# A recommender tower on eight cores: GpSimd gathers only, paced by VectorE's multiplies, and one-hot blocks come from VectorE and ScalarE

## The edit

GpSimd makes no blocks. It issues the 32 gathers, each once the third before it has landed; from the 13th on, a gather (number i from 0) also waits until `int((i - 12) * 1.7) + 1` set multiplies are done. VectorE now makes 32 blocks (23 before), ScalarE 22 (19 before), GpSimd none (12 before). The tables of who makes a block and when are new, and ScalarE copies a picked group to SBUF up to two blocks later.

```diff
-MAKERS = ("VLVAVVVA", "VVVVVLAV", "AVVAVVVL",
-          "VALVVVVVVL", "AAAAAAALLL", "ALLAAAALLA")
+MAKERS = ("VVAVVVAV", "VVAVAVVV", "VVAVVAVV",
+          "AVVVVVVAAV", "VVVAVAVVAV", "AAAAAAAAAA")
...
-PICKED_BY = [16, 29, 36, 36, 37, 37, 45, 46, 47, 49, 49, 54, 54, 54, 54, 54, 54, 54, 54, 54, 54, 54, 54, 54, 54]
-VECTOR_AT = [0, 0, 0, 0, 0, 0, 0, 0, 0, 0, 0, 0, 0, 0, 0, 0, 1, 1, 1, 1, 1, 1, 1]
+PICKED_BY = [16, 27, 34, 37, 37, 44, 46, 49, 49, 51, 51, 54, 54, 54, 54, 54, 54, 54, 54, 54, 54, 54, 54, 54, 54]
+VECTOR_AT = [0, 0, 0, 0, 0, 0, 0, 0, 0, 0, 0, 0, 0, 0, 0, 0, 0, 0, 0, 1, 1, 1, 1, 1, 1, 2, 2, 2, 4, 4, 4, 4]
...
+PACED_FROM = 12
+PACE = 1.7
 AHEAD = 3
-SPACED = 25
...
-            def hots(g, v):
-                n = block_no(g, v)
-                pool.wait_ge(wide_in[g], 16)
-                if n >= HOT_RING:
-                    pool.wait_ge(hot_used, n - HOT_RING + 1)
-                nc.gpsimd.tensor_scalar(hot[:, n % HOT_RING, :], wide[:, g % WIDE_RING, :], row_of(g, v, 0), None,
-                                        ALU.is_equal).then_inc(hot_pool, 1)
-
-            mine = [b for b in BLOCKS if maker(*b) == "L"]
-            pool.wait_ge(early_in, 16)
...
-                    ahead = AHEAD if i < SPACED else 1
-                    if i >= ahead:
-                        pool.wait_ge(gathered[(i - ahead) % AHEAD], 16 * landed(i - ahead, i - ahead))
+                    if i >= AHEAD:
+                        pool.wait_ge(gathered[i % AHEAD], 16 * landed(i - AHEAD, i))
+                    if i >= PACED_FROM:
+
+                        pool.wait_ge(u_ok, int((i - PACED_FROM) * PACE) + 1)
                     pool.indirect_dma_start(
                         x_rows[:, j, n, :], None, table,
                         bass.IndirectOffsetOnAxis(ap=index[:, j, n:n + 1], axis=0),
                     ).then_inc(gathered[i % AHEAD], 16)
-
-                    at, odd = divmod(TURNS * j + n - 1, 2)
-                    if odd == 0 and 0 <= at < len(mine):
-                        hots(*mine[at])
...
-                while copied < PG and block_no(g, v) >= PICK_AT[copied + 1] + 2:
+                while copied < PG and block_no(g, v) >= PICK_AT[copied + 1] + 4:
...
-                pe.wait_ge({"V": hot_dve, "A": hot_act, "L": hot_pool}[maker(g, v)], hots_made(g, v))
+                pe.wait_ge(hot_dve if maker(g, v) == "V" else hot_act, hots_made(g, v))
```

More of the change, by code:

```diff
@@ L194, in tower @@
         hot_dve, hot_square, hot_act, hot_used = sem("hot_dve"), sem("hot_square"), sem("hot_act"), sem("hot_used")
-        hot_pool = sem("hot_pool")
         warm_ok = sem("warm_ok")
```

## The computation

```python
e = jnp.stack([tbl_0[ids[:, 0]], ..., tbl_39[ids[:, 39]]], axis=1)   # 2048 x 40 x 32; tables of 1000 to 125000 rows
# all 780 pairs (i < j) of the 40 fields:
t = jnp.einsum('bpe,pef->bpf', xi, W)          # a 32x32 matrix of each pair
p = jnp.einsum('bpf,bpf->bp', t, xj)
h = p @ dense_w + dense_b                      # 780 -> 16
z = (h - mean) * rsqrt(var + 1e-3) * gamma + beta
h = concatenate([z, dense_ctx], axis=1)        # 32
h = relu(h @ W_top1 + b_top1)                  # 512
h = relu(h @ W_top2 + b_top2)                  # 256
y = h @ W_top3
```

## The kernel as it stood

| | before |
|---|---|
| time, median of 3 runs | 137.56 us (137.25 to 138.22) |
| the profiled execution | 136.93 us, span of its slowest core 135.1 us |
| spans of the eight cores | 130.5 to 135.1 us |
| PE (matmuls) busy | 107.8 us (80%) |
| DVE busy | 82.8 us (61%) |
| ACT busy | 46.7 us (35%) |
| POOL busy | 69.5 us (51%) |
| chain that ended last, largest shares | PE 39%, POOL 26%, DMA 18%, issue 11% |

### Profiler output for the unedited kernel

The page is one execution under the profiler, slowest core; times in us unless marked ns, Lnnn a source line. Parts: engine busy times, 40 slices in busy tenths (PEclk is TensorE's granted clock), DMA queues, the critical chain, the costliest instruction groups (busy, mean ns, idle before and its releaser), DMA issues.

```text
span 135.1 us, 3374 instructions; the slowest of 8 cores (130.5 to 135.1 us)
## 1 busy us (share of the span) xinstructions
PE 107.8 (80%) x1488; PEld 57.4 (42%) x1488; DVE 82.8 (61%) x86; ACT 46.7 (35%) x53; POOL 69.5 (51%) x48
## 2 busy tenths in 40 slices
PE   6403998955907999985479999999984999999692
PEld 5200452422502536532125565644543445547580
DVE  1019999798520577708606848997938669970401
ACT  3019149948407999169950011000000000002210
POOL 0519797999198968989989962343220000000000
PEclk9955589999996899999968999999997579999999
DMA  5899999999999980000000000000000000000000
GB/s 31 149 330 270 249 247 381 357 369 215 200 209 283 389 264 27 10 10 7 10 5 10 12 10 5 5 10 5 10 10 0 0 0 5 0 0 5 0 0 0
DMA packets 5846, 13.83 MB, mean 102 GB/s; under 512 B 1480, under 2 KB 2632, under 8 KB 5576
## 3 DMA queue, kind: packets, MB, share of 16 engines
q1 hardware_dynamic: 4368, 12.55, 33.5%
q0 software_dynamic: 1024, 0.53, 2.4%
q10 hardware_dynamic: 440, 0.55, 1.6%
HBM read 13.62 MB, written 0.00 MB: 101 GB/s over the span
## 4 chain that ended last, share of the span: by engine, by line
PE 39%; POOL 26%; DMA 18%; issue 11%; DVE 2%; ACT 0%; SPq 0%; POOLq 0%; DVEq 0%
POOL hot L228 17%; PE t_ps L442 12%; DMA x_rows<-in_table,index 12%; PE h_ps L491 11%; POOL x_rows L243 9%; PE picked_ps L431 8%; DMA wide<-in_pick_ids 6%; PE t_ps L565 3%; PE t_ps L446 2%; PE t_ps L528 1%; DVE u L373 1%; DVE hid L415 1%; PE t_ps L543 0%; DVE ln_rstd L411 0%; DVE hid L417 0%
## 5 line engine op out<-in xcount | busy, mean ns | idle before, releaser
L373 DVE TENSOR_TENSOR u<-t_ps,x_cols 128x1024 f32<-128x1024 f32 x50 | 58.3, 1217 | 27.6 <-PE t_ps L442 21.4
L243 POOL DMA_INDIRECT x_rows<-in_table,index x32 | 32.6, 1019 | 26.1 <-DMA x_rows<-in_table,index 14.7
L431 PE MATMUL picked_ps<-hot,tables_sb 128*32 128x256 f32 x368 | 26.3, 424 | 19.1 <-POOL hot L228 10.9
L228 POOL TENSOR_SCALAR hot<-wide,early_sb 128x1024 f32<-128x1024 int32 x12 | 36.7, 3060 | 3.5 <-DMA wide<-in_pick_ids 2.9
L442 PE MATMUL t_ps<-x_cols,w_sb 32*128 32x256 f32 x360 | 35.5, 438 | 3.2 <-DVE u L373 2.4
L442 PEld LDWEIGHTS t_ps<-x_cols,w_sb 32*128 32x128 f32 x360 | 21.8, 202 | 17.3 <-issue 10.1
L491 PE MATMUL h_ps<-u,dw 128*16 128x256 f32 x400 | 28.5, 401 | 0.0
L431 PEld LDWEIGHTS picked_ps<-hot,tables_sb 128*32 128x32 f32 x368 | 11.7, 119 | 32.3 <-POOL hot L228 14.1
L354 DVE TENSOR_SCALAR hot<-wide,early_sb 128x1024 f32<-128x1024 int32 x23 | 20.4, 962 | 5.9 <-DMA wide<-in_pick_ids 5.9
L297 ACT ACTIVATE hot<-wide,early_sb 128x1024 f32<-128x1024 int32 x19 | 21.6, 1138 | 6.9 <-DMA wide<-in_pick_ids 6.1
L300 ACT ACTIVATE hot<-hot 128x1024 f32<-128x1024 f32 x19 | 20.1, 1059 | 0.6
(11 more groups left out here) (36 smaller groups left out, 21.3 us busy)
## 6 DMA issues: line engine op xcount, KB each, us to landing
wide<-in_pick_ids SPq DMA_DIRECT2D x6, 512.0 KB, 9.3
tables_sb<-in_pick_tables SPq DMA_DIRECT2D x6, 320.0 KB
dw<-in_dense_w SPq DMA_DIRECT2D x4, 304.0 KB
w_sb<-in_w_pairs SPq DMA_DIRECT2D x1, 1216.0 KB
tables_sb<-in_pick_tables SPq DMA_DIRECT2D x4, 256.0 KB, 10.3
w_sb<-in_w_pairs SPq DMA_DIRECT2D x1, 960.0 KB
w_sb<-in_w_pairs SPq DMA_DIRECT2D x1, 704.0 KB
consts_sb<-in_consts SPq DMA_DIRECT2D x1, 562.0 KB
```

The source lines that it names most:

```text
L228: nc.gpsimd.tensor_scalar(hot[:, n % HOT_RING, :], wide[:, g % WIDE_RING, :], row_of(g, v, 0), None, ALU.is_equal).then_inc(hot_pool, 1)
L243: pool.indirect_dma_start(x_rows[:, j, n, :], None, table, bass.IndirectOffsetOnAxis(ap=index[:, j, n:n + 1], axis=0),).then_inc(gathered[ ...
L373: nc.vector.tensor_tensor(u[:, n % U_RING], t_ps[:, bank:bank + 2], x.to_broadcast([128, 2, 2, PER_CORE]), ALU.mult).then_inc(u_ok, 1)
L431: last = nc.tensor.matmul(pick_ps(g)[r * EMB:(r + 1) * EMB, :], tables_sb[:, PICK_AT[g] + v, r * EMB:(r + 1) * EMB], hot[:, ring, r * PER_ ...
```

## Timing with the edit

Change in run time: -7.1%.

| | before | after |
|---|---|---|
| time, median of 5 runs | 137.25 us (135.85 to 138.22) | 126.63 us (126.39 to 132.54) |
| ratio, with its 95% interval | 1 | 0.929 (0.924 to 0.934) |
| the profiled execution, its longest span | 136.93 us, 135.1 us | 126.63 us, 124.2 us |
| spans of the eight cores | 130.5 to 135.1 us | 119.1 to 124.2 us |
| POOL busy, DVE busy, ACT busy | 69.5, 82.8, 46.7 us | 31.6, 83.3, 52.9 us |

The prediction was 123.4 us (118 to 128.5): right in direction and within its range, 3.2 us too fast. One of the five executions after was a slow one (132.54 us, with a granted clock of 0.87 on two cores of one die), and the ratio is of fast executions alone.

A forecast was written before the change was run, and what follows sets the result against it. Makers of one-hot blocks hold TensorE until the last pick, then the run of multiplies bounds it: 135.1 - 9 - 5 = 121 us of span, plus 2.4 us to the median time, gives 123.4 us (118 to 128.5).

The forecast's parts named there:

- just not stall: Run of multiplies: last gather waits for the 33rd set multiply, the 37th needs it; at least 3.4 us against 3.1 needed.
- The gain of the last eleven duos: In the run of multiplies, eleven double pairs take about 27.5 us instead of 32.8, giving about 5 us.
- The gain ahead of them: At TensorE's picks of one-hot blocks: of 10.9 us idle for GpSimd's blocks, 9 are taken as gained.
- The price of the blocks for VectorE: Until the last block is picked: nine of GpSimd's blocks cost VectorE 9 x 0.75 = 6.8 us more.
- The way to a slower end: Run of multiplies: paced gathers landing some 10 us after issue stall three groups, about 141 us; chance of slower 0.02.
- the 14 that the prediction put together: Whole kernel: 9 us gained at the picks and about 5 us in the run of multiplies.

## Review

### Why the prediction came out right in direction and range, and 3.2 us too fast

**The main cause: GpSimd makes no blocks.** With the new makers of the blocks and their tables, but the gather rule of before, cores 0 to 3 stood at a median of 122.0 us, where the whole change has 122.8 and seven executions of the kernel before, on the same chip as that run, had medians of 130.9 to 133.4. With the pacing taken out and up to three gathers in flight throughout, the die on which gathers do no harm had its cores at 119.5 to 126.0 us; with the whole change the cores stand at 119.1 to 124.2 us, and the kernel before, on the same chip as that run, had 128.6 to 135.7 us. So on cores that close gathers do not disturb, the new makers alone give the gain. Some 3 us of it is the gathers' alone: with the old makers and three gathers in flight to the end, cores 0 to 3 had a median of 128.6 us. The makers' tables of when a block is made or picked were never tried apart from the makers.

**The pacing is what keeps that gain from being lost on one die, and the prediction missed it.** It took the wait for multiplies only as a risk, which should "just not stall"; that much was so, as VectorE had no idle time ahead of its last transpose. But without the pacing the kernel took 140.6 us against 126.6: on one die TensorE came to run one to three instructions at a time, with 0.2 to 1.5 us between them, while gathers were issued 1.25 us apart. With the old rule in place of the pacing (three in flight, and one from the 26th gather on) it took 128.95 us, and the cores of one die lost 4.6 us. GpSimd's blocks had kept the gathers apart before, two and then a block, as core 1 shows, and the last seven went out one by one:

```profile
63.19 1.03 POOL L243 DMA_INDIRECT x_rows<-in_table,index  x1 [0.17 <-issue]
64.49 0.95 POOL L243 DMA_INDIRECT x_rows<-in_table,index  x1 [0.27 <-issue]
65.47 2.86 POOL L228 TENSOR_SCALAR hot<-wide,early_sb 128x1024 f32<-128x1024 int32 x1
68.51 1.03 POOL L243 DMA_INDIRECT x_rows<-in_table,index  x1 [0.18 <-issue]
```

Taking the blocks away took this distance away, and the pacing puts it back. That the time came out within the range is in so far luck: 140.6 us is outside it, and the prediction kept the pacing for no reason of this kind. Distance alone is not enough either: with one gather in flight from the 17th on, both dies ended within 1 us of each other, but the last gathers came so late that VectorE stood 10.4 us on one core, and the kernel took 135.05 us.

**The gain of the last eleven duos: right.** They were to shrink from 32.8 to about 27.5 us, and took 27.3. The prediction took the stretch as a whole; the trace before shows what filled it: 2.5 us of waiting for the last gather, and then 2.3 us more in which VectorE waited for a TensorE that had stood idle with it and came back at a granted clock of 0.50.

**The gain ahead of them: mis-sized, 9 us forecast and 5.4 measured.** The forecast took the 10.9 us of waiting for GpSimd's blocks and gave back 2. What it overlooked is a new wait. With the fifth group's blocks mostly on VectorE and all ten of the sixth on ScalarE, ScalarE ran out of work until the sixth group's ids landed, at 47.17 us; it then made four blocks of 2.13 us ahead of the copy that the next picks need. TensorE stood 4.3 us, and at a granted clock of 0.50 for the 6.1 us after it lost about 3 more (an estimate, half of 6.1). With the copy behind two blocks and not four, the kernel took 123.7 us; with the ids loaded ahead of 2.2 MB of weights, 123.08 us. Either gives back about the missing 3.2 us. The wait cost more than that, though: with the ids loaded earlier, the four cores of one die ended at 111.2 to 112.4 us in the profiled execution, where the change has 119.1 to 123.7 on them, and only close gathers on another core (121.1 us) held up the time. The kernel before had medians of 130.9 to 133.4 us on that die, so some 20 us were gained there, more than the 14 that the prediction put together.

**The price of the blocks for VectorE: too high.** Nine more were put at 6.8 us. In fact 32 blocks kept VectorE busy for 21.6 us, where 23 took 20.4 on the slowest core before: 1.2 us more. On the other cores the 23 took 20.4 to 23.5 us and the 32 take 21.6 to 22.0. A block of VectorE took 0.96 us on average before, and the six slowest, all while GpSimd made a block, 1.51 to 1.61; without GpSimd's blocks it takes 0.745, and never over 0.753. The Trainium skill says in "SBUF — State Buffer", section "Who interferes with whom", that VectorE in a two-port mode and GpSimd contend for a shared pair of ports, that the first to issue holds the pair for its whole instruction, and that the other is blocked fully. That they slow each other the trace shows on both sides (GpSimd's first block took 3.76 us, those after VectorE had done its blocks 2.87). Not a full block, though: while GpSimd's first block ran, from 9.72 to 13.48 us, three blocks of VectorE came to their end and a fourth began. In which mode they ran no run here shows.

**The way to a slower end** was gathers landing 10 us late and stalling the multiplies. It did not come: single gathers landed as late as 10.2 us after their issue, but no transpose of the three later groups waited on any core. The road to a slower kernel lay elsewhere, in gathers too close, not too late.

**What stays open** is why close gathers break up TensorE's instruction stream, and why on one die only, though both dies issue them just as close: cores of one die (4 to 7) in three runs on one chip, all of cores 0 to 3 in the run without pacing, which was on another chip. The trace calls TensorE's idle time "issue", that is, no wait that it shows. A slow load of TensorE's instructions would be one reason; the trace shows no such load under way: in the run without pacing, on core 0, the 16 KB packets of the busiest instruction queue stand at 56 and at 80 us and none between them, and on the undisturbed core 4 at 57, 67 and 75 us. Whether one was asked for and held back it does not show. Nor is it shown whether the distance of the gathers counts or the number of them in flight, as both changed together. Whether the change's own run was on a chip that is so sensitive was not tried.

### What to carry to other kernels

Work that stands between an engine's transfers also spaces them: before it is moved away, ask which transfers will then follow one another closely, and pace these by a counter that the consumer advances. A wait that paces has to be early enough for the data and far enough apart for the others; look at both dies for it, since a loss on one is the time of the kernel. When work moves to another engine, look for the next thing in that engine's program order, here a copy of 0.37 us that stood behind four blocks that waited for a load.

### What the runs showed of the hardware that was not expected

- Gathers issued every 1.25 us broke up TensorE's work on the four cores of one die: 16 sums took 5.9 us, where they take 1.06 at the full granted clock and 1.91 at the lower one. The first pause came some four gathers into the run (gathers from 80.24 us on, the last undisturbed products at 83.41 us). The other die's cores issued theirs just as close and showed nothing; at 2.6 us apart, one in flight, no core did.
- Waiting for multiplies does not rule it out: with the ids loaded earlier, six gathers that had been held back caught up 1.2 us apart on one core, whose TensorE then showed the same pauses. It ended at 121.1 us, the other cores of its die at 116.4 to 116.9 and the undisturbed die at 111.2 to 112.4.
- VectorE's blocks were not slowed by gathers (at most 0.753 us), while gathers issued beside them took up to 1.32 us, and 0.94 alone.
